# VectorE reads a slot's row maxima before that slot's search and first-layer units

**Profiler page.** The page is one execution under the profiler, slowest core; times in us unless marked ns, Lnnn a source line. Parts: engine busy times, 40 slices in busy tenths (PEclk is TensorE's granted clock), DMA queues, the critical chain, the costliest instruction groups (busy, mean ns, idle before and its releaser), DMA issues. The chain is left out here.

```text
span 3987.9 us, 46980 instructions
## 1 busy us (share of the span) xinstructions
PE 2905.5 (73%) x14469; PEld 1744.2 (44%) x14488; DVE 2499.9 (63%) x7269; ACT 1506.0 (38%) x2960; POOL 1008.7 (25%) x868
## 2 busy tenths in 40 slices
PE   0055588877887688868887788768887898798334
PEld 0033435454455345544554445434554455454223
DVE  6546657756675747765775667574775365554688
ACT  0413234542454235523453245423452355255111
POOL 5434231213212411223111322240221000100455
PEclk9977789988998688979998889869897999799556
DMA  5544333224321513133222333150412020200220
GB/s 117 85 64 91 86 48 71 51 45 86 67 54 18 107 21 96 26 88 49 69 49 63 69 67 56 29 103 12 98 27 59 16 69 12 64 17 16 53 63 21
DMA packets 176536, 229.51 MB, mean 58 GB/s; under 512 B 41084, under 2 KB 132778, under 8 KB 176234
## 3 DMA queue, kind: packets, MB, share of 16 engines
q1 hardware_dynamic: 140256, 173.10, 15.7%
q0 software_dynamic: 23168, 47.49, 12.5%
q10 hardware_dynamic: 12810, 5.38, 0.5%
HBM read 137.76 MB, written 25.17 MB: 41 GB/s over the span
## 5 line engine op out<-in xcount | busy, mean ns | idle before, releaser
L1156 ACT ACTIVATE probs<-pc 128x512 f32<-128x512 f32 (+3 forms) x1536 | 736.3, 492 | 1237.9 <-PE acc L1022 621.6
L799 POOL DMA_INDIRECT feats<-table,idx x684 | 675.4, 987 | 1667.7 <-DVE agg L1463 1200.7
L1520 DVE CUSTOM_DVE_ANT_0 ring_m<-ring_m,mask_max 128x128 f32<-128x128 f32 (+3 forms) x1024 | 498.7, 498 | 555.2 <-PE ring_m L966 541.3
L1006 PE MATMUL pc<-qs,ks 128*128 128x512 f32 (+3 forms) x1536 | 685.5, 454 | 108.9 <-ACT qs L1133 80.8
L966 PE MATMUL ring_m<-ks,qs 96*128 96x512 f32 (+3 forms) x1536 | 630.1, 443 | 140.4 <-issue 62.1
L1022 PE MATMUL acc<-probs,values 128*64 128x512 f32 (+3 forms) x3072 | 623.8, 530 | 0.0
L1524 DVE TENSOR_REDUCE mrow<-ring_m 128x1 f32<-128x512 f32 x512 | 351.0, 686 | 258.2 <-PE ring_m L966 244.4
L1006 PEld LDWEIGHTS pc<-qs,ks 128*128 128x128 f32 x1536 | 304.9, 199 | 355.9 <-ACT probs L1156 173.1
L966 PEld LDWEIGHTS ring_m<-ks,qs 96*128 96x128 f32 x1536 | 329.3, 221 | 225.0 <-DVE mrow L1520 91.5
L832 POOL TENSOR_TENSOR outs<-outs,pad 128x1024 f32<-128x1024 f32 x32 | 68.1, 2129 | 998.4 <-DVE outs L1555 998.2
L1022 PEld LDWEIGHTS acc<-probs,values 128*64 128x64 f32 x3072 | 197.7, 144 | 275.4 <-issue 229.4
(11 more groups left out here) (282 smaller groups left out, 4543.5 us busy)
## 6 DMA issues: line engine op xcount, KB each, us to landing
adj<-in_adj SPq DMA_DIRECT2D x128, 512.0 KB, 4.8
qs<-parts_h SPq DMA_DIRECT2D x192, 128.0 KB
qs<-probs SPq DMA_DIRECT2D x96, 128.0 KB
qs<-parts_l SPq DMA_DIRECT2D x96, 128.0 KB
feats<-table,idx POOLq DMA_INDIRECT x684, 5.2
x_d<-x SPq DMA_DIRECT2D x16, 512.0 KB, 3.9
ks<-parts_h SPq DMA_DIRECT2D x64, 128.0 KB, 2.5
x<-in_x SPq DMA_DIRECT2D x9, 512.0 KB, 5.0
```

The costliest lines, as they stand in the source:

```text
L799: nc.gpsimd.indirect_dma_start((feats_odd if odd else feats)[h][:, slot - h * HALF[0], :], None, table[0:TROWS, :] if opening else table[: ...
L1006: last = nc.tensor.matmul(pc[k % 2][:, 0:w], ks[:, n, cols(j)], qs[p // 2 % 2][:, n, s0:s0 + w], start=True, stop=not own)
L1156: nc.scalar.activation(probs[k % PROBS][:, 0:w], pc[k % 2][:, 0:w], ACT.Exp, scale=SCALE).then_inc(pr_ready, 1)
L1520: nc.vector.tensor_tensor_reduce(out=src[:, 0:w], in0=src[:, 0:w], in1=mask_max[:, HALF_N - w:], scale=1.0, scalar=-3.4e38, op0=ALU.add, o ...
```

**Old kernel.**

| | before |
|---|---|
| median of 3 runs | 3999.99 us (3962.36 to 4003.59) |
| the profiled execution's own time | 3989.55 us |
| its span | 3987.9 us |
| PE busy (matmul) | 2905.5 us (73%) |
| PEld busy (weight load) | 1744.2 us (44%) |
| DVE busy | 2499.9 us (63%) |
| ACT busy | 1506.0 us (38%) |
| POOL busy | 1008.7 us (25%) |
| granted TensorE clock, mean | 0.856 |

**Computes.**

```python
def _L0_gnn_ref(A, X, W, b):                      # the "search" and the first layer
    mask = A != 0
    scores = jnp.where(mask, -jnp.arange(N), -inf)
    vals, idx = jax.lax.top_k(scores, 25)         # the first 25 neighbours of each row
    feats = jax.vmap(lambda x, i: x[i])(X, idx)
    agg = jnp.where(valid, feats, -inf).max(axis=2)
    agg = where(degree <= 25, maximum(agg, 0), agg)
    return relu(concatenate([X, agg], -1) @ W + b)

def _L0_ffn_ref(x, ...):                          # one of 32 experts for each row
    e = argmax(x @ router_w.T + router_b, -1)
    return relu(relu(x @ W1[e] + b1[e]) @ W2[e] + b2[e])

def _L1_gnn_ref(hidden, adj, ...):                # a softmax over the neighbours
    e = leaky_relu(einsum('bid,bjd,rd->bijr', hidden, hidden, a_rel) + e_time, 0.2)
    alpha = softmax(where(adj in 1..5, e[..., adj - 1], NEG), -1)
    return alpha @ hidden

def _L1_ffn_ref(x, ...):                          # causal attention, 4 heads x 4 experts
    sx = einsum('bsh,ndh->bnsd', x, hl_w) + hl_b
    q, k, v = sx @ wq[n, e], sx @ wk[n], sx @ wv[n]
    scores = einsum('bnesd,bntd->bnest', q, k) * d ** 0.5 + causal
    qkv = softmax(scores, -1) @ v                 # the softmax takes each row's maximum
    ...                                           # gate over experts, two layer norms, a small MLP

def reference(x, adj, ...):
    x = x + _L0_gnn_ref(adj, _layernorm(x), ...)
    x = x + _L0_ffn_ref(_layernorm(x), ...)
    x = x + _L1_gnn_ref(_layernorm(x), adj, adj, ...)
    return x + _L1_ffn_ref(_layernorm(x), ...)
```

**Patch.** In VectorE's walk over the slots, every `max` job of a slot is now taken ahead of the slot's mixing steps and units; the other jobs that VectorE reads stay behind the units.

```diff
@@ -1586,7 +1586,7 @@
                     for slot in range(SLOTS_ALL):
                         mine = [n for n in maps_jobs(slot) if reader(n) == "dve"] if maps is not None else []
 
-                        soon = [n for n in mine if MAPS_NO[n] + MAPS_BUFS in SLOT_JOBS[slot]]
+                        soon = [n for n in mine if n[0] == "max" or MAPS_NO[n] + MAPS_BUFS in SLOT_JOBS[slot]]
                         for name in soon:
                             maps_job(name)
                         for m in range(MIXED) if mixing is not None else []:
@@ -1594,8 +1594,9 @@
                                 mixing_step(m)
                         for layer, name in units(slot, "dve"):
                             {"first": first_unit, "search": search_unit, "opening": opening_unit}[layer](name)
-                        for name in mine[len(soon):]:
-                            maps_job(name)
+                        for name in mine:
+                            if name not in soon:
+                                maps_job(name)
```

**Estimate beforehand.** TensorE was taken to set the pace in the merged stages. From 3999.99 us, about 55 us of product waits go and 15 us come back through later first-layer units: about 3960 us, range 3895 to 4030 us.

**After the run.** Change in run time: +1.4%.

The changed kernel takes 4046.43 us (median of 4 runs, 4038.31 to 4048.03) and the kernel before 3994.74 us in the same comparison: a ratio of 1.014 with a 95% interval of 1.0081 to 1.02. It is slower by about 52 us.

What follows compares the result with a forecast made beforehand.

Steps and rivals of the forecast that it cites:

- the units that come later: First layers' units come one maximum later; TensorE's waits for exponentials and normalized rows grow about 0.3 us per place, costing 15 us.
- TensorE sets the pace: In the merged stages, nearly all VectorE idle time ahead of row maxima awaits TensorE's product: 541.3 us and 244.4 us.
- work that VectorE saves is worth nothing by itself: In the merged stages, the change counts only where TensorE waits for VectorE; no size given for saved VectorE work.
- A unit of 1 to 2 us stands in front of the readers: Old order delays the maxima that free TensorE's three product buffers; example: 1.92 us idle, next product stands 1.04 us.
- About 55 of the 69.6 us that TensorE waits for the readers go: With VectorE reading in TensorE's order, about 55 us of the 48.4 + 21.2 = 69.6 us product waits go.
- 52 places: TensorE's waits behind VectorE's work: 43 places for the exponentials (77.1 us) plus 9 more, with normalized rows at 46.9 us.
- The strongest way to the other side: Later units hit a late chain: 52 places grow about 1.5 us, hardly 25 us saved; about 4053 us; over 1% slower: 0.15.

**Why the prediction was wrong.**

The prediction was 3960 us, faster by 1%; the time was 4046.43 us against 3994.74 us, a ratio of 1.014.

The main cause of the loss is that in two slots of a pass, 36 and 174, the maxima went ahead of the search's `plan` unit, whose three register reads keep VectorE idle for about 2 us. Before, those reads ran while VectorE had to wait for TensorE's product (all of them at the one place, by an estimate about 1.56 of 1.95 us at the other). Now they come behind it, in front of work that TensorE needs next: the one-hot mask of the hidden layers, and the leaky ReLU that leads to the exponentials. TensorE stands 2.78 us at the one, where it had not stood, and 4.80 us instead of 0.77 us at the other, in six passes: about 41 us. The prediction had priced the units that come later at 15 us in all, spread thinly, and this is the step that failed. With only the three maxima of these two slots moved the kernel took 4054.58 us (ratio 1.0147, the whole loss); with all the others moved and these not, 4010.49 us (ratio 1.0032, interval from 0.9998). With everything moved but the register reads put into a later unit it took 3988.96 us beside 3979.38 us (ratio 1.0027, interval from 0.9994). So the reads at their new place, more than the plan's arithmetic or the general delay, make the loss. That last run moved the reads of all eight plan units of a pass and hid a part of them beside other instructions, so it does not show the two places by themselves.

The Trainium skill, in "DMA: Bandwidth & Descriptors", section "Latency and other measured facts", gives a floor of about 600 ns for a `tensor_load`. The trace agrees if each of the three reads is one such load and they run one behind the other: 1.96 us of idle time is about 0.65 us each. The trace does not show the reads singly.

Point by point:

- *TensorE sets the pace, work that VectorE saves is worth nothing by itself, and only TensorE's waits for VectorE count.* The first half held: VectorE's busy time fell by 15.8 us and the kernel got slower. The second left out the matmuls' own time, which rose by 28.7 us (last point).
- *A unit of 1 to 2 us stands in front of the readers, as at 2019.18 us of the trace before, where a maximum starts after 1.92 us of idle time that no product caused.* The idle time was misread. It was the register reads of another plan unit: its write of the three numbers (L1431) ends at 2017.27 us, just in front. The changed kernel has the same idle time, 1.92 us, at 2058.45 us, behind its own plan. TensorE's wait of 1.04 us at this place did go, as forecast: its product starts at 2057.01 us without a wait. But the reads were moved behind some maxima and not removed. They were a cost that only changes its place, and nowhere did the prediction ask what TensorE needs right behind their new place.
- *About 55 of the 69.6 us that TensorE waits for the readers go.* Mis-sized: 25.0 us went (69.6 to 44.6). The wait for one of the two readers, the unmasked maxima, even rose, from 21.2 to 28.0 us. Counting TensorE's waits at other lines for the same readers, it fell from 95.1 to 59.4 us.
- *The later first-layer units give back about 15 us, 0.3 us at each of 52 places.* The way of counting failed: the loss does not spread over many places. In the changed kernel two stalls in six passes each, one new and one longer, make most of it.
- *The strongest way to the other side: the 52 places each grow by a whole maximum, about 1.5 us, to about 4053 us.* The time came close to it by luck, for the mechanism was another: with the old order in two slots alone the kernel took 4010.49 us (ratio 1.0032), so what the other slots lose and win nearly cancels.
- *No term for the clock.* In the profiled executions the same 14469 matmuls took 28.7 us longer, 2905.5 to 2934.2 us, at a mean granted clock of 0.843 instead of 0.856. The first stall lies where TensorE is at 1.2 GHz after a stretch with much idle time; in one pass the clock rose about 13 us later after the start of that stretch than before. That delay is not the stall's alone: with the old order back in the two slots TensorE stood only 0.35 us there, and the stretch still took 27.09 to 29.23 us at a mean clock of 0.71 to 0.79, against 24.27 to 28.50 us at 0.74 to 0.89 before the change and 29.67 to 31.99 us at 0.69 to 0.76 behind it. The second stall lies where TensorE is at 2.4 GHz, and the clock falls to 1.2 GHz in and behind it, for longer than it did there before (two windows of 6 us average 0.67 and 0.50, before 0.94 and 0.78). With the register reads put later, which shortens both stalls, the 14469 matmuls took 2905.8 us again. That the stalls bring the clock down is still only read from such traces; no run held the clock and changed the stall alone, so the clock's own part of the 52 us is not measured.

The Trainium skill, in "TensorE: Matmul & The Clock Gate", section "What's actually happening", says that the lower clock is the default and that activity lifts it. The trace agrees in direction: the mean clock is 0.67 in the 6 us in which the second stall leaves TensorE 1.34 us of work, and 0.50 in the 6 us behind them.

Why the part that worked brought nothing: with the register reads put later, TensorE's waits for the readers of the maxima were 58.7 us instead of 95.1 us, and its waits in all were 1059.8 us instead of 1061.5 us (sums over the view of TensorE's waits). What it no longer waited for maxima it waited for other things that VectorE now does later: the normalized rows, 46.9 to 56.5 us; the exponentials, 77.1 to 84.9 us; the one-hot operands, 8.4 to 11.6 us, and their mask, 2.6 to 5.9 us. This is read from that run's waits, and no run took it apart.

**What to carry to other kernels.**

A reorder on an engine with slack moves every fixed cost in its queue, idle ones too: before it, find each of them, see which wait hides it now, and ask what the slowest engine needs right behind its new place. Idle time without a releaser shows some of these costs, but the program has to be read for the rest: at the two places that made the loss, the profile before put the idle time (1.95 and 2.51 us) down to TensorE's product and showed nothing of the reads. Reads into registers belong where their engine waits anyway, or just ahead of their first use. A stall of a few microseconds on TensorE need not be its whole price: here, in the profiled executions, about half of the difference was the same matmuls at a lower granted clock.

**What the runs showed of the hardware that was not expected.**

A pass of about 430 us has 192 maxima, and the order of three of them was worth 1.5% of the time. Three register reads directly behind the write that they read left VectorE idle for 1.92 to 1.97 us at the places shown; where no wait covered them the trace has them only as idle time put down to "issue", and where one did, under that wait. With a leaky ReLU or a maximum between the write and the reads, 0.64 and 1.45 us of idle time were left.
